# First expert layer: routing earlier among the shared units, tails zeroed from two queues, double buffers for rows and results, an even number of blocks

**Profiler page.** One profiled execution on the slowest core, in us unless ns is written; L12 is line 12 of the kernel. 1 busy time (PEld: TensorE's weight loads), 2 busy tenths in 40 slices (PEclk: granted clock), 3 DMA queues, 4 the chain that ended last, 5 costly groups with the idle time before them and its releaser, 6 DMA issues.

```text
span 1087.4 us, 22926 instructions
## 1 busy us (share of the span) xinstructions
PE 954.2 (88%) x6714; PEld 768.2 (71%) x6715; DVE 562.2 (52%) x1412; ACT 569.8 (52%) x2248; POOL 417.2 (38%) x747
## 2 busy tenths in 40 slices
PE   5999999795878499999999999994269999999993
PEld 4788877553656377777777787773258888888882
DVE  3677888662333379999877777887210001101010
ACT  4677877410222176767676777772134444444442
POOL 4333325540322455545333433365442223233222
PEclk9999999898999699999999999996589999999997
DMA  7312131134556211111002200012464223343324
GB/s 245 127 64 73 50 107 45 58 117 141 181 169 191 79 40 36 40 34 39 2 1 89 93 16 10 10 62 85 165 182 124 39 39 70 90 121 80 81 39 106
DMA packets 66223, 90.78 MB, mean 83 GB/s; under 512 B 7317, under 2 KB 57065, under 8 KB 66089
## 3 DMA queue, kind: packets, MB, share of 16 engines
q0 software_dynamic: 17776, 42.63, 14.8%
q1 hardware_dynamic: 48376, 47.29, 13.6%
HBM read 53.23 MB, written 38.76 MB: 85 GB/s over the span
## 4 chain that ended last, share of the span: by engine, by line
PE 68%; DMA 7%; DVE 7%; issue 6%; POOL 5%; SPq 5%; ACT 1%; POOLq 0%; DVEq 0%; ACTq 0%
PE bank L1776 11%; PE bank L1785 11%; PE bank L1506 8%; PE bank L1533 7%; PE bank L1520 6%; DMA room<-xg_d 4%; PE bank L1549 4%; PE bank L1476 4%; POOL xg_d L664 3%; PE bank L1483 3%; PE bank L1491 3%; PE bank L1715 2%; DVE PT L971 2%; PE bank L1513 1%; PE bank L1542 1%
## 5 line engine op out<-in xcount | busy, mean ns | idle before, releaser
L801 ACT ACTIVATE Pr<-bank,negm 128x128 f32<-128x128 f32 x768 | 273.4, 378 | 53.4 <-DVE negm L964 48.3
L1776 PE MATMUL bank<-room,w 128*128 128x256 f32 (+1 forms) x672 | 156.3, 361 | 14.3 <-issue 12.0
L801 ACT ACTIVATION_READ_ACCUMULATOR Pr<-bank,negm 128x1 f32 x768 | 166.0, 216 | 0.0
L1423 DVE TENSOR_TENSOR room<-bank,b_cur 128x512 f32<-128x512 f32 x21 | 14.5, 692 | 262.6 <-PE bank L1785 243.1
L1776 PEld LDWEIGHTS bank<-room,w 128*128 128x128 f32 x672 | 122.5, 195 | 32.7 <-issue 14.0
L964 DVE TENSOR_REDUCE negm<-bank 128x4 f32<-128x512 f32 x192 | 131.0, 684 | 26.3 <-PE bank L1513 12.2
L971 DVE COPY PT<-bank 128x512 f32<-128x512 f32 x192 | 130.3, 679 | 19.2 <-PE bank L1520 13.5
L1520 PE MATMUL bank<-ident,Pr 128*128 128x128 f32 x768 | 110.6, 275 | 5.5 <-ACT Pr L801 5.5
L1506 PE MATMUL bank<-room,Qt 32*128 32x256 f32 x768 | 108.7, 400 | 2.2 <-POOL room L575 1.1
L1533 PE MATMUL bank<-PT,Vpad 128*32 128x128 f32 x1536 | 102.5, 276 | 4.4 <-DVE PT L971 4.3
L1533 PEld LDWEIGHTS bank<-PT,Vpad 128*32 128x32 f32 x1536 | 76.7, 109 | 37.9 <-DVE PT L971 19.6
(11 more groups left out here) (258 smaller groups left out, 1708.0 us busy)
## 6 DMA issues: line engine op xcount, KB each, us to landing
w<-in_L_ffn_e_w POOLq DMA_DIRECT2D x16, 1024.0 KB, 7.7
yg_d<-zeros SPq DMA_DIRECT2D x31, 256.0 KB, 2.5
room<-xg_d SPq DMA_DIRECT2D x22, 265.0 KB, 2.7
room<-xg_d SPq DMA_DIRECT2D x22, 256.0 KB, 2.9
yg_d<-room SPq DMA_DIRECT2D x21, 256.0 KB, 2.1
ctx<-in_ctx SPq DMA_DIRECT2D x32, 128.0 KB, 2.0
xg_d<-zeros SPq DMA_DIRECT2D x16, 256.0 KB, 2.2
xg_d<-zeros SPq DMA_DIRECT2D x8, 265.0 KB, 2.9
```

The source lines that it names most:

```text
L801: i = act.activation(Pr[g % 2][:, j, :], ps_S[g][:, P * j:P * j + P], ACT.Exp, bias=negm[g][:, j:j + 1], accum_out=sums[p][:, h:h + 1])
L1776: m = pe.matmul(ps_h[f % 4][:, 0:n], w1[p][:, c, P * f:P * f + P], xgT[:, c, 0:n], start=(c == 0), stop=(c == DC - 1))
```

**Starting point.**

- time, median of 3 runs: 1092.09 us (1091.7 to 1092.7)
- span of the profiled execution: 1087.4 us
- TensorE matmul busy: 954.2 us (88%)
- VectorE busy: 562.2 us (52%)
- ScalarE busy: 569.8 us (52%)
- GpSimd busy: 417.2 us (38%)
- DMA, mean over the span: 83 GB/s

**Computes.**

```python
    shared = jax.nn.silu(xf @ Sg) * (xf @ Su) @ Sd
    probs = jax.nn.softmax(xf @ Wr, axis=-1)
    topk_p, topk_i = jax.lax.top_k(probs, K)              # E, K, F = 16, 2, 128; D = 256
    cw = jnp.zeros((T, n_exp)).at[jnp.arange(T)[:, None], topk_i].add(topk_p)

    def step(acc, ew):
        wg, wu, wd, c = ew
        y = jax.nn.silu(xf @ wg) * (xf @ wu) @ wd
        return (acc + y * c[:, None], None)
    routed, _ = jax.lax.scan(step, jnp.zeros_like(xf), (Wg, Wu, Wd, cw.T))
    return routed + shared
```

**Patch.** Ranks, places and counts move from shared unit 2 to unit 0, the output places from unit 3 to 1, the block table from unit 4 to 2, and TensorE's ranking matmuls from behind unit 1's gate and up to behind unit 0's. The 16 tails are zeroed half from SyncE's queue and half from ScalarE's, two after each of units 1 to 4, unrolled in place of a loop. Rows land in two buffers (in XL, which this layer does not otherwise use), and VectorE copies each to the buffer that TensorE turns. Results go to two buffers, and ScalarE's queue stores them. The gate half of a block signals by itself, so Silu may start ahead of the up half. The number of blocks is rounded up to even; an added block belongs to the last expert, and its rows are those at the table's start. The diff, cut:

```diff
+        xg_in = [XL[:, 2 * i:2 * i + 2, :] for i in range(2)]
+        y_out = [XL[:, 4 + 2 * i:6 + 2 * i, :] for i in range(2)]
...
         MOST = (2 * NT - 1) // BT + E0
+        MOST += MOST % 2
...
+        def zero_tail(eng, phase, e):
+
+            r = eng.value_load(behind[phase][0:1, e:e + 1], min_val=0, max_val=NE[phase] * CAP - BT)
+            eng.dma_start(xg_d[phase][bass.ds(r, BT), :].rearrange("(h p) d -> p h d", p=P),
+                          zeros[:, :, 0:(D, ROW)[phase]]).then_inc(s_zero[phase], 16)
...
-            def block_moves(phase):
...
-                with sp.Fori(0, n_e) as e:
-
-                    r = sp.value_load(behind[phase][0:1, bass.ds(e, 1)], min_val=0, max_val=n_e * CAP - BT)
-                    sp.dma_start(xg_d[phase][bass.ds(r, BT), :].rearrange("(h p) d -> p h d", p=P), zeros[:, :, 0:width]).then_inc(s_zero[phase], 16)
...
-                def store(k):
-                    sp.wait_ge(s_yo[0], k + 2)
-                    sp.dma_start(yg_d[bass.ds(k * BT, BT), :].rearrange("(h p) d -> p h d", p=P), ysb[:, :, :]).then_inc(s_yst, 16)
...
-                    for k in range(1, LAG):
-                        load(first_row(k), k)
-                    with sp.Fori(0, n - LAG) as k:
-                        load(first_row(k + LAG), k + LAG)
-                        store(k)
...
+            def block_loads0():
+                sp.wait_ge(s_behind[0], 1)
+                for e in range(0, E0, 2):
+                    zero_tail(sp, 0, e)
+                sp.wait_ge(s_tab[0], 1)
+                n = all_blocks(sp, 0)
+                sp.wait_ge(s_zero[0], 16 * E0)
+                sp.wait_ge(s_scat[0], 32 * NB)
+                sp.wait_ge(s_clear, 16 * MOST)
+
+                def load(r, p):
+                    sp.dma_start(xg_in[p], xg_d[0][bass.ds(r, BT), :].rearrange("(h p) d -> p h d", p=P)).then_inc(s_xin[p], 16)
+
+                load(0, 0)
...
+                load(first_row(0, 1), 1)
+                with sp.Fori(1, n >> 1) as i:
+                    for p in range(2):
+                        r = first_row(0, 2 * i + p)
+                        sp.wait_ge(s_xc, 2 * i + p + 1)
+                        load(r, p)
...
                 act.activation(act_g[u % 2][:, :], ps_g[u % 2][:, :], ACT.Silu).then_inc(s_silu, 1)
+                if 1 <= u <= 4:
+                    act.wait_ge(s_behind[0], 1)
+                    for e in range(4 * u - 3, 4 * u, 2):
+                        zero_tail(act, 0, e)
...
-            with act.Fori(0, all_blocks(act, 0)) as k:
-                act.wait_ge(s_bh[0], k + 1)
...
+            def store_outputs(k, p):
+                act.wait_ge(s_yo[0], k + 2)
+                act.dma_start(yg_d[bass.ds(k * BT, BT), :].rearrange("(h p) d -> p h d", p=P), y_out[p]).then_inc(s_yst[p], 16)
+
+            def gates0(k, p, store):
+                act.wait_ge(s_bh[0], 2 * k + 1)
+                act.wait_ge(s_bmul, k + 1)
                 act.activation(act_g[0][:, 0:BT], ps_h[0][:, 0:BT], ACT.Silu).then_inc(s_bact[0], 1)
+                if store:
+                    store_outputs(k - 2, p)
                 block_tokens(0, k + 1)
...
+                if phase == 0:
+
+                    odd, total = pad[:, 0:1], pad[:, 1:2]
+                    link(dve.tensor_scalar(tab_f[:, TR:TR + nk], block_no[:, :], 2.0, st[:, n - 1:n], ALU.mult, ALU.is_lt))
+                    link(dve.tensor_reduce(total, tab_f[:, TR:TR + nk], AX_X, ALU.add))
+                    link(dve.scalar_tensor_tensor(odd, total, 2.0, st[:, n - 1:n], ALU.mult, ALU.subtract))
+                    link(dve.tensor_tensor(total, st[:, n - 1:n], odd, ALU.add))
+                    link(dve.scalar_tensor_tensor(packed[:, n - 1:n], odd, 2.0, packed[:, n - 1:n], ALU.mult, ALU.add))
...
-                if u == 2:
+                if u == 0:
                     ranks_out(0, 2)
                     place(0, 2)
                     count_blocks(0)
-                if u == 3:
+                if u == 1:
                     place_outputs()
-                if u == 4:
+                if u == 2:
                     table(0, None)
...
+            def block_in(k, p, i):
+                dve.wait_ge(s_xin[p], 16 * i + 16)
+                dve.wait_ge(s_xgT[0], k + 1)
+                dve.tensor_copy(xg[:, :, 0:D], xg_in[p]).then_inc(s_xc, 1)
 
             def block_hidden(k):
                 dve.wait_ge(s_bact[0], k + 1)
+                dve.wait_ge(s_bh[0], 2 * k + 2)
                 dve.wait_ge(s_bhid, k + 1)
...
-            def block_output(k):
+            def block_output(k, p, i):
                 dve.wait_ge(s_by[0], k + 2)
-                wait(dve, s_yst, 16 * k)
-                dve.tensor_scalar(ysb[:, :, :].rearrange("p h d -> p (h d)"), ps_y[:, :], 1.0, None, ALU.mult).then_inc(s_yo[0], 1)
-
-            n = all_blocks(dve, 0)
-            block_hidden(0)
-            block_hidden(1)
-            block_output(0)
-            with dve.Fori(2, n) as k:
+                wait(dve, s_yst[p], 16 * i)
+                dve.tensor_scalar(y_out[p], ps_y[:, :].rearrange("p (h d) -> p h d", h=2), 1.0, None, ALU.mult).then_inc(s_yo[0], 1)
...
+            with dve.Fori(1, last >> 1) as i:
+                for p in range(2):
+                    k = 2 * i + 2 + p
+                    block_in(k + 1, 1 - p, i + 1 + p)
+                    block_hidden(k)
+                    block_output(k - 1, 1 - p, i + p)
...
-                pe.wait_ge(s_xg[phase], 16 * k + 16)
+                if phase == 0:
+                    pe.wait_ge(s_xc, k + 3)
+                else:
+                    pe.wait_ge(s_xg[1], 16 * k + 16)
...
                     pe.wait_ge(s_wTe, len(raw_names))
-                if u == 1:
                     rank(0, 2)
                     totals(0)
...
+                wait(pe, s_bact[0], k)
+                for c in range(DC):
+                    m = pe.matmul(ps_h[0][:, 0:BT], wg[p][:, c, :], xgT[:, c, :], start=(c == 0), stop=(c == DC - 1))
+                m.then_inc(s_bh[0], 1)
                 pe.wait_ge(s_bmul, k + 1)
-                for w, ps in ((wg[p], ps_h[0]), (wu[p], ps_h[1])):
-                    for c in range(DC):
-                        m = pe.matmul(ps[:, 0:BT], w[:, c, :], xgT[:, c, :], start=(c == 0), stop=(c == DC - 1))
+                for c in range(DC):
+                    m = pe.matmul(ps_h[1][:, 0:BT], wu[p][:, c, :], xgT[:, c, :], start=(c == 0), stop=(c == DC - 1))
```

More of the change, by code:

```diff
@@ L166, in build @@
         first = sb("first", [P, E0])
+        pad = sb("pad", [P, 2])
         pw = room[0][:, 0, :, :].rearrange("p h (k e) -> p (h k) e", e=E0)
@@ L283, in build @@
         s_xg = [sem(f"s_xg{i}") for i in range(2)]
+        s_xc = sem("s_xc")
+        s_xin = [sem(f"s_xin{i}") for i in range(2)]
+        s_yst = [sem(f"s_yst{i}") for i in range(2)]
         s_xgT = [sem(f"s_xgT{i}") for i in range(2)]
@@ L291, in build @@
         s_yo = [sem(f"s_yo{i}") for i in range(2)]
-        s_yst = sem("s_yst")
         s_yb = sem("s_yb")
@@ L326, in build @@
         BATCH = [(0, NB // 2), (NB // 2, NB - 4), (NB - 4, NB)]
-        RT = [[0, 22, 44], [89, 118, 147]]
+        RT = [[0, 22, 44], [95, 124, 153]]
         CHOICE = [17, 18]
@@ L436, in _ @@
                 load0(sp, s_wS, p, a["L0_ffn_Sg"][:, cols], a["L0_ffn_Su"][:, cols], a["L0_ffn_Sd"][cols, :])
-            def block_moves(phase):
[L440 to L448, removed]
-                with sp.Fori(0, n_e) as e:
-                    r = sp.value_load(behind[phase][0:1, bass.ds(e, 1)], min_val=0, max_val=n_e * CAP - BT)
-                    sp.dma_start(xg_d[phase][bass.ds(r, BT), :].rearrange("(h p) d -> p h d", p=P), zeros[:, :, 0:width]).then_inc(s_zero[phase], 16)
[L453 to L461, removed]
-                def load(r, k):
[L464 to L467, removed]
-                def store(k):
-                    sp.wait_ge(s_yo[0], k + 2)
-                    sp.dma_start(yg_d[bass.ds(k * BT, BT), :].rearrange("(h p) d -> p h d", p=P), ysb[:, :, :]).then_inc(s_yst, 16)
-                if phase == 1:
-                    load(0, 0)
-                    with sp.Fori(1, n) as k:
-                        load(first_row(k), k)
[L477 to L481, removed]
-                    for k in range(1, LAG):
-                        load(first_row(k), k)
-                    with sp.Fori(0, n - LAG) as k:
-                        load(first_row(k + LAG), k + LAG)
-                        store(k)
[L487 to L490, removed]
@@ L492, in _, with first_row @@
-            block_moves(0)
+            def first_row(phase, k):
+                return sp.value_load(tab[phase][0:1, bass.ds(TR + k, 1)], min_val=0, max_val=NE[phase] * CAP - BT)
+            def block_loads0():
[16 more added lines that the diff above has]
+                        load(r, p)
+                sp.wait_ge(s_xc, n + 1)
+                load(0, 0)
@@ new lines, in block_loads1 @@
+            def block_loads1():
```

(85 more changed lines are left out.)

**Forecast.** Two stretches of the first expert layer were taken as bound by waits, not TensorE: late tails and row loads into one buffer. Gains of 8 + 8 + 1, less about 1 us, gave 16 us off: 1076 us, between 1069 and 1084.

**Outcome.** Run time went down by 1.4%.

The changed kernel took 1076.24 us (median of 4 runs, 1073.16 to 1078.97) against 1091.98 us before, a ratio of 0.9858 (95% interval 0.984 to 0.9876). That is 15.7 us less, where 16 were forecast.

The account below looks back on a forecast made before the run.

Parts of the forecast that it names:

- 8 us to the start: First expert layer: rows in SBUF before the shared units end, first transposes near 259 instead of 267.17, gaining 8 us.
- 8 to the blocks: First expert layer's blocks: two row buffers, 22 blocks in 84 us where 21 took 92, 8 us less.
- 1 to the last store: End of the blocks: two result buffers take one store wait, about 1 us, off.
- the 92 us: Kernel before: 21 blocks from 267.2 to the last output copy at 359.1, or 4.4 us each.
- The 1 us taken off for expert 1's weights: Loss of about 1 us, as these weights are still loaded only when the shared units end.
- The start, forecast at 259 us: First transposes of the first expert layer near 259 us, a gain of 8 us.
- the 1 us allowed for the table: Shared units: 1 us allowed for VectorE's longer table, as VectorE is busy 8.19 of 10 us there.
- The time of a block, forecast at 3.8 us: Block with two row buffers: TensorE's work plus a short wait for turned rows, 3.8 us where it was 4.4.
- TensorE's work was put at 3.6 us: Per block by busy times: eight products of 0.26, four transposes of 0.16, four down products of 0.26.
- The stage was forecast at 84 us: 22 blocks of the first expert layer take 84 us, 8 less although one is added.
- The rival: Blocks: extra copy joins VectorE's chain, 4.8 us a block, 106 us for 22, time 1098 us; slower 0.03.

**Why the prediction was right, and where its terms were off.**

**Main cause.** The time fell by 15.7 us because two waits of TensorE were taken away. First, the zeroed tails now end before the shared units do, so TensorE stands 2.21 us between the shared units and the first block in place of 9.13. With this part undone (ranks, places and table late again, and all tails in a loop on SyncE) the ratio to the kernel before was 0.9931 in place of 0.9858, 8.0 us worse (an estimate from the two intervals: 5 to 11). Second, rows and results each have two buffers, and a block takes 3.69 us in place of 4.41. With one row buffer again the ratio was 0.9965, and with one result buffer again 0.9969, 11.7 and 12.1 us worse. These prices add up to more than 15.7 us, so how much is due to each part depends on the order in which they are undone: the start is worth 3 to 8 us and the buffers 7 to 12. In the traces the blocks start 3.1 us earlier and 22 of them take 11.5 us less than 21 did. The prediction named both parts and gave 8 us to the start, 8 to the blocks and 1 to the last store. The earlier Silu and the stores' move to another queue were never undone, so they may be needed too; alone, with one row buffer, they brought a block to 4.35 us only.

**That the sum came so close is luck.** The forecast of 16 us was 8 + 8 + 1 - 1. In the traces the start gave 3.1 and the stage of blocks 11.5, which makes 14.6. The 1 us for the last store's wait was counted twice: in the kernel before, that wait of 2.30 us stands ahead of the last output copy, inside the 92 us from which the 8 were worked out. The 1 us taken off for expert 1's weights was not seen: up to 280.95 us, in the fifth block, the gate products wait for nothing but the turned rows. The span fell by 12.8 us, less than 14.6, because 2.3 us were lost again before the second expert layer's blocks, for a cause that stays open. The median time fell by more than the span; the profiled execution of the kernel before was a short one, 1087.4 us, where its executions beside the experiments span 1089.5 us or more.

**The start, forecast at 259 us, was 264.08.** The direction was right and the size was not: 3.1 us earlier instead of 8. About 1.7 us of that is not the change's, as the profiled run came to the shared units that much later (213.89 against 212.16 us) after code that is the same in both; in two other kernels with the same early routing the shared units began at 211.9 and 212.3 and the blocks at 261.9 and 262.2, about 5 us earlier than before. The shared units then took 47.98 us in place of 45.88, because TensorE waits 0.80 us for the expert choice and 1.98 us in place of 0.48 for VectorE's addition behind the longer table; the 1 us allowed for the table was too little. With the table back at its old unit that wait was still 1.90 us. Last, 2.21 us pass from the last shared product to the first transposes (two additions of 1.28 together, small memsets, a copy of 0.43), for which the forecast had nothing.

**What a late start costs.** With the routing late and the tails in a loop the blocks start at 268.78, 4.7 us after the changed kernel's 264.08. The clock averages 0.75 over the 10 us from 270, where the changed kernel has 1.00, and the stage of blocks takes 82.3 us in place of 81.1. The span of that profiled execution is 6.6 us longer, 1081.2 against 1074.6: 4.7 of the start, 1.2 of the stage, and 0.7 behind it.

**The time of a block, forecast at 3.8 us, was 3.69, for another reason.** TensorE's work was put at 3.6 us by dividing the busy time of each group by its matmuls and adding up. The terms, eight of 0.26, four of 0.16 and four of 0.26, in fact add up to 3.76. Busy times of neighbouring groups overlap in the profile: those of one undisturbed block add up to 1.10 + 1.03 + 0.60 + 1.03 = 3.76 us, but the chain of waits shows 3.11 us from start to start. The rest of the 3.69 us is mainly slow first blocks, the drain at the end, and 5.4 us of waits ahead of gate products, which the forecast did not name. With most of the weights of experts 4 to 15 left out they were 3.4 us, so some 2 us of them hang on the size of those loads; the time, 1072.0 us, was no better than that of two other kernels with whole weights (ratios 0.9819 against 0.9811 and 0.9821). The stage was forecast at 84 us and took 81.1.

**What made blocks shorter was named too narrowly.** The forecast gave the 8 us to the second row buffer and only 1 us to the second result buffer, for the last stores. With one row buffer a block took 4.35 us, and with one result buffer 4.31 us, each almost the 4.41 of before (1090.9 and 1090.6 us, where the kernel before took 1094.4 on that chip). A row load of 2.7 to 3.6 us behind 0.67 us of transposes and a store of 2 to 3.4 us behind a 0.7 us copy are two loops of about the same length, and removing one leaves the other. The last two output copies do start 0.9 us closer together (2.06 us apart, 2.99 before), which is the 1 us of the forecast, but it is part of the stage's gain and no addition to it.

**The rival did not occur.** VectorE's extra copy was feared to lengthen a chain to 4.8 us a block. It took 420 ns, not the 0.7 us taken from the output copy, and VectorE is busy 36.6 of 81.1 us in the blocks. The Trainium skill, VectorE: DVE Perf Modes, section "Mode 2×_2P — use both read ports for one tensor", says that a float copy within SBUF may read on both ports and that one from PSUM cannot; the trace agrees, 420 ns against 683 ns for the same 128x512 elements.

**Two pieces of the change were not needed together.** With the routing back at its old units, but tails unrolled on two queues, the time was 1073.3 us and the blocks began at 260.8; with the routing early and all tails on SyncE, unrolled, 1073.7 us and 262.2. Either is enough without the other, and both intervals overlap with the changed kernel's. Late routing with unrolled tails on SyncE alone was not run, nor early routing with the loop. Estimates from the rows: sixteen unrolled tails from 231.6 us on, at 1.2 to 1.5 us each, are issued by 250 to 256 us, and the loop's 30.15 us from 221.3 on end at 251.5. Some 5 to 6 us for the last tail's landing and the first row load come behind. So the early loop would be just in time for the shared units' end near 260, and late unrolled tails on one queue may or may not be.

**The second expert layer has a like wait, and the change did not help it.** TensorE stands 22.26 us ahead of that layer's blocks (20.96 before), although its eight tails lost their loop as well and were issued in 9.69 us in place of 12.54.

**What to carry to other kernels.**

When a loop waits for a load in each turn, look for the second loop of like length behind it (here the store) before pricing a buffer: the gain comes only when both are loosened, and each seems nearly worthless if tried alone. Read TensorE's time per turn from the chain of waits, not from the sum of its groups' busy times. Check that two terms of a sum do not hold the same wait, and do not take a sum that comes out right for proof of its terms. When several measures bring work forward, ask which deadline they must meet; once it is met, the others bring nothing, and early routing even brought a new wait of 0.80 us for the expert choice.

**What the runs showed of the hardware.**

- A tail issued in a loop with a register index took 1.9 us (16 in 30.15 us on SyncE), unrolled 1.2 us (16 in 18.66 us), though the loop ran some 11 us later among the shared units; in the second expert layer it was 1.6 us in a loop (8 in 12.54 us) and 1.2 us unrolled (8 in 9.69 us). Split on two queues, SyncE's eight took 11.61 us, 1.5 us each, so the second queue halved the count but not the time. Why one issue takes longer then was not examined.
- Weight loads of 8 KB landed 2.7 to 3.0 us after their issue, those of 128 KB 3.4 to 3.7 us (medians by matrix; single ones of 128 KB took up to 5.6 us). The Trainium skill, DMA: Bandwidth & Descriptors, section "Anatomy of one DMA — SWDGE (gpsimd) path", gives a fixed part of about 2.0 us that does not scale with the size. The trace agrees that most of the time is fixed, at a somewhat higher figure.
- The granted clock from 260 to 270 us was 0.60 with 9.13 us of idle TensorE ahead of the blocks, and 0.83 with 2.21 us. With the routing back at its old units it was 1.00, with the same 2.21 us of idle time, so the length of this wait alone does not set it.
